# Pair stage of a graph and slice-attention layer: logits of 63 slices, one small GpSimd operation for two, and another order on GpSimd

## The edit

The columns of the logits are reordered from head by head to slice by slice (column = slice x 8 + head). The weights of the last slice of a head are taken off those of the other 63, once, in the edge stage. The logits' matmuls then make only the first 504 columns; the last eight, one for each head, are set to zero once, ahead of the loop. The maximum and the subtraction read the bank by head with a step of eight columns; what they write is laid out as before. The two small GpSimd operations become one addition of a constant table; for this, ScalarE writes the third pair of numbers (a Relu with a bias of minus the bound, on 128x2) next to the variances. The roots move in front of the low part of y.

```diff
 part_scale (edge stage, VectorE)
-    c_f[:, k, :].rearrange("p (h g) -> p h g", h=HEADS)
+    c_f[:, k, :].rearrange("p (g h) -> p h g", h=HEADS)
 part_split (edge stage, VectorE)
+    then(v.tensor_tensor(c_f[:, :, 0:USED].rearrange("p k (g h) -> p k g h", h=HEADS),
+                         c_f[:, :, 0:USED].rearrange("p k (g h) -> p k g h", h=HEADS),
+                         c_f[:, :, USED:HG].unsqueeze(2).to_broadcast([P, KC, SLICES - 1, HEADS]),
+                         ALU.subtract))
 pair stage, GpSimd, ahead of the loop
+    pool.memset(least[:, 0:2, :], LN_EPS).then_inc(ones_y, 1)
+    pool.memset(least[:, 2, :], NORM_EPS * NORM_EPS).then_inc(ones_y, 1)
+    pool.memset(minus_least[:, :], -NORM_EPS * NORM_EPS).then_inc(ones_y, 1)
 pair stage, GpSimd, a step
+                        if inside(s - 2, PAIRS):
+                            pool.wait_ge(norm2_ready, s - 1)
                         gate(pool)
-                        pool.tensor_scalar(squares[:, r2, 0:4].rearrange("p (a t) -> p a t", a=2), mv[:, r2, :, :, 1],
-                                           LN_EPS, 1.0, ALU.add, ALU.mult).then_inc(var_ready, 1)
-                    if inside(s - 2, PAIRS):
-                        pool.wait_ge(norm2_ready, s - 1)
-                        gate(pool)
-                        pool.tensor_scalar(squares[:, r2, 4:6], norm2[:, r2, :], NORM_EPS * NORM_EPS, 1.0, ALU.max,
-                                           ALU.mult).then_inc(norm2c_ready, 1)
-                    n, r2, r4, gslot, t0 = at_pair(turn, j, 6)
-                    if inside(n, PAIRS):
-                        at_least(pool, sums_in, n - 3)
-                        pool.wait_ge(yH_ready, n + 1)
-                        pool.tensor_tensor(yL[:, r4, :, 0:D], y[:, r2, :, 0:D], yH[:, r4, :, 0:D].bitcast(F32),
-                                           ALU.subtract).then_inc(yL_ready, 1)
+                        pool.tensor_tensor(squares[:, r2, :].rearrange("p (a t) -> p a t", a=3), mv[:, r2, :, :, 1],
+                                           least[:, :, :], ALU.add).then_inc(var_ready, 1)
...
-                        if inside(s - 2, PAIRS):
-                            pool.wait_ge(norm2c_ready, s - 1)
                         pool.wait_ge(var_ready, s + 1)
                         pool.tensor_tensor(roots[:, r4, :], squares[:, r2, :], minus_half[:, :],
                                            ALU.pow).then_inc(pow_ready, 1)
+                    n, r2, r4, gslot, t0 = at_pair(turn, j, 6)
+                    if inside(n, PAIRS):
+                        at_least(pool, sums_in, n - 3)
+                        pool.wait_ge(yH_ready, n + 1)
+                        pool.tensor_tensor(yL[:, r4, :, 0:D], y[:, r2, :, 0:D], yH[:, r4, :, 0:D].bitcast(F32),
+                                           ALU.subtract).then_inc(yL_ready, 1)
 pair stage, VectorE
-                        v.reduce_max(top[:, :], heads(banks[BL // 2].rearrange("p t n -> p (t n)")),
+                        v.reduce_max(top[:, :].rearrange("p (t h) -> p t h", t=2),
+                                     banks[BL // 2].rearrange("p t (g h) -> p t h g", h=HEADS),
                                      AX).then_inc(top_ready, 1)
...
-                        v.tensor_tensor(heads(e[:, r2, :]), heads(banks[BL // 2].rearrange("p t n -> p (t n)")),
-                                        top[:, :].unsqueeze(2).to_broadcast([P, 2 * HEADS, SLICES]),
+                        v.tensor_tensor(e[:, r2, :].rearrange("p (t h g) -> p t h g", t=2, h=HEADS),
+                                        banks[BL // 2].rearrange("p t (g h) -> p t h g", h=HEADS),
+                                        top[:, :].rearrange("p (t h) -> p t h", t=2).unsqueeze(3).to_broadcast(
+                                            [P, 2, HEADS, SLICES]),
                                         ALU.subtract).then_inc(shifted, 1)
 pair stage, ScalarE, after the second copy of the turned w
+                    n, r2, r4, gslot, t0 = at_pair(turn, j, 1)
+                    if inside(n, PAIRS):
+                        at_least(act, var_ready, n + 1)
+                        act.wait_ge(norm2_summed, n + 1)
+                        act.activation(mv[:, r2, 2, :, 1], norm2[:, r2, :], ACT.Relu,
+                                       bias=minus_least[:, :]).then_inc(norm2_ready, 1)
 pair stage, TensorE
+                for t in range(2):
+                    pe.matmul(bank[BL + t][:, :], zero_bf[:, 0:P], zero_bf[:, :], start=True, stop=True)
...
-                                pe.matmul(bank[BL + t][:, :], yTH[:, r2, at], CL[:, k, :], start=(k == 0), stop=False)
-                                pe.matmul(bank[BL + t][:, :], yTL[:, r2, at], CH[:, k, :], start=False, stop=False)
-                                last = pe.matmul(bank[BL + t][:, :], yTH[:, r2, at], CH[:, k, :], start=False,
+                                to = bank[BL + t][:, 0:USED]
+                                pe.matmul(to, yTH[:, r2, at], CL[:, k, 0:USED], start=(k == 0), stop=False)
+                                pe.matmul(to, yTL[:, r2, at], CH[:, k, 0:USED], start=False, stop=False)
+                                last = pe.matmul(to, yTH[:, r2, at], CH[:, k, 0:USED], start=False,
                                                  stop=(k == KC - 1))
```

More of the change, by code:

```diff
@@ L19 @@
 HG = HEADS * SLICES
+USED = HG - HEADS
 KC = D // P
@@ L155, in early_tiles @@
             bn = sb("bn", [P, 2, 2, 2, 6], stack=stage)
-            mv = sb("mv", [P, 2, 2, 2, 2], stack=stage)
+            mv = sb("mv", [P, 2, 3, 2, 2], stack=stage)
             squares = sb("squares", [P, 2, 6], stack=stage)
@@ L634, in part_scale @@
                     for k in range(KC):
-                        last = v.tensor_tensor(c_f[:, k, :].rearrange("p (h g) -> p h g", h=HEADS),
+                        last = v.tensor_tensor(c_f[:, k, :].rearrange("p (g h) -> p h g", h=HEADS),
                                                bank[BC + k][:, :].rearrange("p (h g) -> p h g", h=HEADS),
@@ L749, in pair_stage @@
             norm2 = sb("norm2", [P, 2, 2], stack=stage)
+            least = sb("least", [P, 3, 2], stack=stage)
+            minus_least = sb("minus_least", [P, 1], stack=stage)
             unit = sb("unit", [P, 2, 2 * D], stack=stage)
@@ L772, in pair_stage @@
             norm2_ready = sem("norm2_ready")
-            norm2c_ready = sem("norm2c_ready")
+            norm2_summed = sem("norm2_summed")
             pow_ready = sem("pow_ready")
@@ L847, in on_gpsimd @@
                 pool.memset(zero_bf[:, :], 0.0).then_inc(ones_y, 1)
-                pool.wait_ge(ones_y, 6)
+                pool.memset(least[:, 0:2, :], LN_EPS).then_inc(ones_y, 1)
+                pool.memset(least[:, 2, :], NORM_EPS * NORM_EPS).then_inc(ones_y, 1)
+                pool.memset(minus_least[:, :], -NORM_EPS * NORM_EPS).then_inc(ones_y, 1)
+                pool.wait_ge(ones_y, 9)
                 def step(turn, j):
@@ L856, in step @@
                             pool.wait_ge(aggr2, s - 3)
+                        if inside(s - 2, PAIRS):
+                            pool.wait_ge(norm2_ready, s - 1)
                         gate(pool)
-                        pool.tensor_scalar(squares[:, r2, 0:4].rearrange("p (a t) -> p a t", a=2), mv[:, r2, :, :, 1],
-                                           LN_EPS, 1.0, ALU.add, ALU.mult).then_inc(var_ready, 1)
-                    if inside(s - 2, PAIRS):
-                        pool.wait_ge(norm2_ready, s - 1)
-                        gate(pool)
-                        pool.tensor_scalar(squares[:, r2, 4:6], norm2[:, r2, :], NORM_EPS * NORM_EPS, 1.0, ALU.max,
-                                           ALU.mult).then_inc(norm2c_ready, 1)
+                        pool.tensor_tensor(squares[:, r2, :].rearrange("p (a t) -> p a t", a=3), mv[:, r2, :, :, 1],
+                                           least[:, :, :], ALU.add).then_inc(var_ready, 1)
+                    s, r2, r4, gslot, t0 = at_pair(turn, j, 0)
+                    if inside(s, PAIRS + 4):
+                        at_least(pool, z_ready, s - 3 if inside(s - 4, PAIRS) else 0)
+                        at_least(pool, unit_ready, s - 5)
+                        at_least(pool, y_ready, s - 7)
+                        pool.wait_ge(var_ready, s + 1)
+                        pool.tensor_tensor(roots[:, r4, :], squares[:, r2, :], minus_half[:, :],
+                                           ALU.pow).then_inc(pow_ready, 1)
                     n, r2, r4, gslot, t0 = at_pair(turn, j, 6)
@@ L870, in step @@
                                            ALU.subtract).then_inc(yL_ready, 1)
[L871 to L875, removed]
-                        if inside(s - 2, PAIRS):
-                            pool.wait_ge(norm2c_ready, s - 1)
-                        pool.wait_ge(var_ready, s + 1)
-                        pool.tensor_tensor(roots[:, r4, :], squares[:, r2, :], minus_half[:, :],
```

(8 more changed lines are left out.)

## What the kernel has to compute

```python
# x: 50000 x 256, 12500 edges, 8 heads of 64, 64 slices
h   = layernorm(x)
out = relu(concat([h, mean_over_edges(h[src])]) @ W + b)
x   = x + out / maximum(norm(out), 1e-12)
y   = layernorm(x)
fx_mid, x_mid = y @ W_fx + b_fx, y @ W_x + b_x             # 8 heads of 64 each
w   = softmax((x_mid @ W_slice + b_slice) / temp, axis=-1)  # over the 64 slices of a head
slice_token = einsum('bhnc,bhng->bhgc', fx_mid, w) / (w.sum(rows) + 1e-5)
out_slice   = attention of the slices among themselves
x   = x + einsum('bhgc,bhng->bhnc', out_slice, w) @ W_out + b_out
```

## Baseline

| | |
|---|---|
| median of 3 runs | 2599.8 us (2599.28 to 2601.7) |
| the profiled execution | 2599.06 us, its span 2596.6 us |
| granted TensorE clock, mean | 0.985 |
| busy share of the span: TensorE, VectorE, GpSimd, ScalarE | 96%, 90%, 72%, 71% |
| chain that ended last, by engine | TensorE 85%, VectorE 1%, GpSimd 1% |

### Profiler output for the unedited kernel

The page is one execution under the profiler, slowest core; times in us unless marked ns, Lnnn a source line. Parts: engine busy times, 40 slices in busy tenths (PEclk is TensorE's granted clock), DMA queues, the critical chain, the costliest instruction groups (busy, mean ns, idle before and its releaser), DMA issues.

```text
span 2596.6 us, 54159 instructions
## 1 busy us (share of the span) xinstructions
PE 2503.6 (96%) x14434; PEld 2143.9 (83%) x14435; DVE 2334.7 (90%) x4740; ACT 1838.4 (71%) x3546; POOL 1874.1 (72%) x1612
## 2 busy tenths in 40 slices
PE   7877699999999999999999999999999899999999
PEld 5666588888888888888888888888887688888888
DVE  6877799999999999999999999999997688888888
ACT  3444588888888888888888888888887333333332
POOL 6777699999999999999999999999999000000000
PEclk9999899999999999999999999999999799999999
DMA  8996243443434344343434434333332799999996
GB/s 309 353 358 209 99 157 145 153 154 142 157 145 154 144 151 156 140 159 145 152 146 151 156 139 160 145 151 148 149 139 98 268 379 379 374 379 376 378 377 262
DMA packets 152447, 541.28 MB, mean 208 GB/s; under 512 B 18710, under 2 KB 20104, under 8 KB 152398
## 3 DMA queue, kind: packets, MB, share of 16 engines
q1 hardware_dynamic: 141480, 515.50, 52.3%
q0 software_dynamic: 9504, 24.39, 3.0%
q10 hardware_dynamic: 1414, 0.83, 0.1%
HBM read 272.53 MB, written 269.70 MB: 209 GB/s over the span
## 4 chain that ended last, share of the span: by engine, by line
PE 85%; DVE 1%; POOL 1%; issue 1%; ACT 0%; POOLq 0%; DVEq 0%; ACTq 0%
PE banks L1286 14%; PE banks L1287 7%; PE banks L1092 7%; PE banks L1096 7%; PE banks L1094 7%; PE banks L1076 7%; PE banks L1074 7%; PE banks L1075 7%; PE banks L1108 6%; PE banks L1147 3%; PE banks L1148 3%; PE banks L1149 3%; PE banks L1119 3%; PE banks L1131 3%; POOL w L900 0%
## 5 line engine op out<-in xcount | busy, mean ns | idle before, releaser
L1286 PE MATMUL banks<-MLH,wTH 128*128 128x512 f32 x1568 | 545.2, 392 | 3.2 <-DVE MLH L1339 3.2
L885 POOL TENSOR_TENSOR wL<-w,wH 128x1024 fp32r<-128x1024 f32 x196 | 472.0, 2408 | 2.8 <-ACT wH L1022 2.7
L1287 PE MATMUL banks<-MLH,wTL 128*128 128x256 f32 x1568 | 439.0, 280 | 0.0
L1365 ACT ACTIVATE wTH<-wTg 128x2048 fp32r<-128x2048 f32 x98 | 188.1, 1919 | 351.2 <-PE banks L1287 351.2
L900 POOL TENSOR_TENSOR w<-e,erec 128x1024 f32<-128x1024 f32 x196 | 374.5, 1911 | 0.3 <-DVE erec L980 0.3
L1286 PEld LDWEIGHTS banks<-MLH,wTH 128*128 128x128 f32 x1568 | 295.1, 188 | 68.8 <-ACT MLH L1384 3.5
L1092 PE MATMUL banks<-wL,yH 128*128 128x512 f32 (+1 forms) x784 | 328.1, 418 | 1.4 <-POOL wL L885 1.4
L1074 PE MATMUL banks<-CL,yTH 128*128 128x512 f32 x784 | 325.1, 415 | 3.7 <-DVE yTL L985 3.6
L1096 PE MATMUL banks<-wH,yH 128*128 128x512 f32 (+1 forms) x784 | 311.0, 397 | 0.0
L1094 PE MATMUL banks<-wH,yL 128*128 128x512 f32 (+1 forms) x784 | 309.9, 395 | 0.0
L1076 PE MATMUL banks<-CH,yTH 128*128 128x512 f32 x784 | 309.4, 395 | 0.0
(11 more groups left out here) (202 smaller groups left out, 6694.0 us busy)
## 6 DMA issues: line engine op xcount, KB each, us to landing
wT_s<-wT SPq DMA_DIRECT2D x196, 512.0 KB, 3.1
wTg<-wT_s SPq DMA_DIRECT2D x98, 1024.0 KB, 7.2
nbr<-fill SPq DMA_DIRECT2D x98, 512.0 KB
ns<-nbr SPq DMA_DIRECT2D x98, 512.0 KB, 4.9
x_s<-x SPq DMA_DIRECT2D x98, 512.0 KB, 2.7
x1g<-x_s SPq DMA_DIRECT2D x98, 512.0 KB, 8.9
xs<-in_x SPq DMA_DIRECT2D x97, 512.0 KB, 3.8
out_x<-res SPq DMA_DIRECT2D x97, 512.0 KB, 5.9
```

The lines of the kernel that those rows point to most:

```text
L885: pool.tensor_tensor(wL[:, r2, :], w[:, r2, :], wH[:, r2, :].bitcast(F32), ALU.subtract).then_inc(wL_ready, 1)
L1286: pe.matmul(to[:, :], wTH[:, r, at], MLH[:, k, :], start=(k == 0), stop=False)
L1287: last = pe.matmul(to[:, D:2 * D], wTL[:, r, at], MLH[:, k, D:2 * D], start=False, stop=(k == HC - 1))
```

## Forecast, written ahead of the run

The prediction took TensorE as the limit of the pair stage and GpSimd as the next. 2599.8 us less 8.5 for the columns plus 0.5 for one-time work gave 2591.8 us, range 2586 to 2601 us.

## Measured

About level: a run takes 0.38% less time than it did.

| | before | after |
|---|---|---|
| median of 6 runs | 2600.36 us (2599.28 to 2607.39) | 2591.14 us (2589.93 to 2592.66) |
| ratio | | 0.9962, 95% interval 0.9952 to 0.9972 |
| span of the profiled execution | 2596.6 us | 2589.6 us |
| us a pair, 400 to 1900 us | 8.743 | 8.695 |

The medians differ by 9.2 us; the ratio of the runs puts the gain at 0.38%. The pace of a pair is worked out from the starts of the maximum of the logits, which runs once a pair: 170 steps in 1486.3 us before and 172 in 1495.6 us after. The difference, 0.048 us, times 196 pairs is 9.3 us.

What follows compares the result with a forecast made beforehand.

Steps and rivals of the forecast that it cites:

- The predicted time: Whole kernel: 2591.8 us, from 8.5 us less on TensorE over 196 pairs and 0.5 us more; chance of faster 0.71.
- The price of a column: TensorE's logits matmuls: 0.232 us for each start of 512 columns, or 0.453 ns a column.
- The 0.5 us for the work that runs once: Outside the repeated pairs: the zeroing, the memsets and the subtraction of weights add about 0.5 us together.
- The step that failed: Pair stage: TensorE, 8.74 us a pair, is the limit; GpSimd, busy 8.50 us a pair, is only the next.
- The merging: GpSimd: operations of 195 and 221 ns become one of about that size, taking about 0.25 us from 8.7.
- The order: GpSimd: roots 1.33 us earlier, low part of y about 1 us later; neither worth time by itself.
- The way to a slower kernel: VectorE's two 1.21 us PSUM passes half as long again: 9.55 us a pair, near 2758 us; chance of slower 0.16.
- ScalarE's added operation: ScalarE, pair stage: one more 128x2 operation, about 0.2 us, with near 0.9 us to spare.

## Review

### Why the time was right and the account of it was not

**The main cause.** In the pair stage two engines were full at the same pace before the change, TensorE at 512 columns, 8.74 us a pair, and GpSimd with its two small operations, 8.72 us where TensorE had only 448. The gain needs both to be shortened. With the 504 columns alone the kernel took 2600.25 us, and with the GpSimd part alone (the one small operation, the new order and ScalarE's Relu) 2601.76 us, against 2599.83 us before; the whole change took 2591.14 us against 2600.36 us, and without the new order on GpSimd it took 2590.75 us.

- *The predicted time*, 2591.8 us, came from eight columns of twelve matmuls at 0.453 ns, 8.5 us over 196 pairs. The price of a column was right: 0.228 us for 504 columns, 0.232 us for 512. A pair fell by 0.048 us (8.743 to 8.695), where 0.0435 us was forecast, so 9.3 us over the stage. Once GpSimd no longer holds it, TensorE paces the stage.
- *The 0.5 us for the work that runs once* had no row behind it. In the trace after, the subtraction of the weights alone takes 1.18 us on VectorE, and no run shows how much of the one-time work the end felt.
- *The step that failed* is that TensorE was the limit and GpSimd, at 8.50 us of busy time, only the next, which leaves it 0.24 us. The 0.24 us were no slack: they were gaps of 0.08 to 0.09 us at the small operations, and from one w to the next GpSimd took 8.74 us with no wait for another engine. The prediction therefore gave the columns the whole gain and the merging none. It did say that GpSimd falls further than TensorE and does not hold it back, and that held; it did not see that without the merging GpSimd would have held it. By its account the columns alone would have given the gain, and they gave none. With 448 columns and the old GpSimd part the kernel still took 2598.67 us; with the new part, 2537.97 us. That the time came right in spite of this step is luck: both halves were in the same change.
- *The merging* was sized at 0.25 us a step. With 448 columns and the low part of y still in front of the roots, an undisturbed step took 8.20 us where the old part took 8.72, so 0.52 us: the second operation and the gaps around both. In the new order the roots wait 0.17 us for the one small operation in front of them, which gives part of this back. Either size is more than the 0.05 us that TensorE freed, and so the error of size did not reach the time.
- *The order* was called worth no time by itself. At 504 columns that is so (2590.75 us without it). At 448 it is not: the merging alone took 2598.11 us and both edits 2537.97 us, and the trace without the new order shows VectorE's 128x2 operation held behind GpSimd in about every third step. The order alone, with two small operations in front of the roots, took 2628.23 us: there the roots wait 0.27 us.
- *The way to a slower kernel*, VectorE's reads of PSUM in steps of eight columns, did not come: 1214 and 1213 ns against 1214 and 1215. The page "VectorE: DVE Perf Modes" of the Trainium skill, in "Mode 1× (REGULAR) — the baseline", says that this mode makes no assumptions on strides or PSUM operands and gives one result a cycle; the trace agrees as far as the step goes.
- *ScalarE's added operation* took 0.28 us, not 0.2, and found room.

What stays open: why at 504 columns, with the merging alone, the long hold never arises. No run moved that operation against GpSimd's while leaving the rest. How early it comes does not settle it: with the merging alone and 448 columns it was held for 2.37 us where it came 0.43 us ahead of GpSimd's w, and for only 0.46 us where it came 0.41 us ahead. The new order alone at 504 columns was not run.

### What to carry to other kernels

An engine whose instructions follow each other with no marked wait can be full, even when its busy share is 97%: measure its step from start to start, not by its busy time. But look for instructions that take longer than they do elsewhere: VectorE had no marked wait for another engine before the change either, and some 0.9 us of its step was one small operation held by GpSimd. Where two engines are full at the same pace, each shortening looks worthless alone, so test them together, and take far more than planned off one engine (here 64 columns instead of eight) to see the floor of the other. A TensorE shown as 99% busy may be waiting inside its matmuls: compare the distances of the starts with those of the same matmuls elsewhere (here 0.37 us against 0.12).

### What the runs showed of the hardware

VectorE's operation of two columns with both inputs in SBUF is held by GpSimd's running one. Before the change (timeline, VectorE, then GpSimd):

```profile
1005.70 1.05 DVE L926 SCALAR_TENSOR_TENSOR shift<-mv,roots 128x2 f32<-128x2 f32 x1
```

```profile
1005.44 1.30 POOL L893 TENSOR_TENSOR x<-unit,xs 128x512 f32<-128x512 f32 x1
```

It ends at 1006.75, GpSimd's at 1006.74; unheld, in the kernel with 448 columns and the merging alone, it took 0.14 us. The page "SBUF — State Buffer" of the Trainium skill, in "Who interferes with whom", says that a VectorE instruction with two SBUF inputs contends with a GpSimd instruction that reads SBUF, and that issue order decides who blocks; the trace agrees here, where GpSimd's operation came first. With the merging alone and 448 columns a hold of 2.37 us spans the end of one GpSimd operation and the whole of the next: VectorE's came in at 998.84, GpSimd's w started only at 999.27 and still went first, so in this step the order of arrival did not decide. In the same kernel VectorE's operation came in at 1016.65, w at 1017.06, and there VectorE's was held for only 0.46 us, to the end of the running operation. In that kernel GpSimd's waits behind such holds cost 0.51 us a pair. In the changed kernel, with its 504 columns, the operation never took more than 0.47 us between 400 and 1900 us, and no other engine is marked as waiting for it.
